# Two scans over 4096 tokens: z, the gate and the output product for a core's own 1024 tokens alone

## The chip, the cores and the metric

The kernel runs on the eight cores of one Trainium2 chip, one copy of the program on each, with no traffic between cores. The metric is the device time of the slowest core, in microseconds (us). Engines are called PE (TensorE), ACT (ScalarE), DVE (VectorE), POOL (GpSimd) and SP (the queue that issues most DMAs).

## The reference, cut to what matters

The layer normalises image tokens in a permuted order, runs one selective scan forward and one backward over them, gates each with silu(z), and puts the results back in the order of two more permutations:

```
x1 = permute(spiral_eye, x);  x2 = flip(x1)            # 4096 tokens of 256, batch of 2
m  = mamba(layernorm(x1 or x2))                          # one set of weights per direction
mamba(u): x, z = split(u @ in_proj)                      # 512 channels each
          x = silu(causal_conv4(x));  dt, B, C = split(x @ x_proj)
          delta = softplus(dt @ dt_w + dt_b)
          h = h * exp(delta * A) + delta * x * B[t]      # 16 states per channel, one token after another
          y = sum_s(h * C[t]) + D * x
          return (y * silu(z)) @ out_proj
out = conv_w @ concat(permute(despiral, m1), permute(despiral_r, m2)) + conv_b
```

The product with conv_w is folded into out_proj beforehand, so each direction gives 256 numbers a token, and the two directions' rows are added. A core puts out 1024 of one image's 4096 tokens. Since the scan runs through all tokens, each core computes x, delta, B, C and h for all 4096 tokens in both directions; z, the gate and the product with out_proj are needed only for the tokens that it puts out.

## The kernel before

**Units and steps.** A direction is cut into 8 chunks of 512 tokens; the 16 chunks of both directions are units 0 to 15. The 512 channels are four blocks of 128 partitions. A unit has 16 steps, and a step g = 16 n + s takes two of the 16 states for two channel blocks, which makes four (channel block, state) blocks of 128x512. Steps 0 to 7 of a unit are the first half of the channels, 8 to 15 the second.

**One step.** POOL multiplies u = delta x by B for all four blocks at once (L1109, into one of five buffers `hb`), ACT writes exp(delta A) into four PSUM banks (L987), DVE scans each block (L1168) and multiplies three of the four by C (L1174); POOL multiplies the fourth by C three steps later (L1061; in steps 1, 5, 9 and 13 of units 6 to 15 it takes two, `vector_blocks`). PE then turns the products and adds them up over the 16 states in PSUM (L679, `sum_block`, three steps after the scan). POOL may begin step g only when the sums of step g-5 are done. ACT writes the exponential of a block as soon as DVE has read that bank in the step before. B and C arrive over SP's queue, broadcast from `bc_scr`: B has two buffers (`load_b`, L551), C has four (`load_c`, L560). The same queue brings one piece of 512 KB of the permutation matrices in most steps (`load_piece`, L507).

**The products of a unit.** Beside the sums PE makes the products that prepare the next unit and finish the last one, in the order that the table `STEPS` writes by hand: `make` puts each into one of two PSUM banks in turn (`g_ps`), and `take` is ACT's copy out of that bank. A product waits until the product two before it was taken; where that was a step-size product (`d0` to `d3`), also until DVE has read it (`step_sizes`, L1147, steps 9 and 14). `x0`..`x3` (L628) and `c0`..`c3` (L638) are the input product and the convolution of the next unit, `proj` (L644) and `d0`..`d3` (L649) its B, C and step sizes; `z0`..`z3` (L628) the gate's product of this unit; `t0`..`t3` (L655) turn the summed y back to channels by tokens; `o0`, `o1` (L665) are the product with out_proj. `f` (L596) finds a tile's row numbers in a permutation matrix, `n` (L602) turns a tile of normalised tokens, `w` folds the weights.

PE and ACT work through their lists in order, so one that waits holds all behind it. In steps 10 and 15 ACT takes the products only in the step after (`LATE_STEPS`). At step 5 (`SILU_AFTER`) ACT loads another function table, applies silu to x of the next unit (L876) and z of the last one (L880), and loads the old table again (L1025). Sums of a half are copied out of PSUM at steps 10 and 2 (`take_sums`, L871). POOL multiplies y by silu(z) in four gates at steps 7 to 10 (`gate`, L1075), and ACT stores the result of 512 tokens by 256 to `tok_scr` (L800).

**Ends.** Ahead of unit 0 stand the first loads, the search for the first eight tiles' rows and their normalisation. In units 0 to 5 the other 24 tiles are found, gathered by POOL (`gather_x`, L1081), normalised and turned; units 6 to 13 find the rows of the output permutations. After unit 15 the last half is turned, gated on DVE and multiplied; POOL gathers the first direction's rows from `tok_scr` (L1139). Then come, in blocks of their own with a barrier after each, two programs for matrices that aren't permutations, which are jumped over here, and the epilogue: POOL gathers the second direction's rows (L1313), DVE adds both and the bias (L1347, L1349), ACT stores the output.

## Time and profile before

| | |
|---|---|
| time, median of 3 runs | 2017.71 us (2011.5 to 2093.59) |
| the profiled execution | 2013.04 us, span of its slowest core 2011.2 us |
| cores, first to last instruction | 1994.7 to 2011.2 us |
| busy, share of the span | POOL 87%, DVE 86%, ACT 76%, PE 74% |
| first scan, last product with C | 122.5 us, 1962.3 us |
| multiplying by B (L1109), 256 times | 4535 ns each |
| scan of a block (L1168), 1024 times | 1280 ns each |
| product with C on DVE (L1174), 1024 less POOL's | 677 ns each |
| exponential (L987), 1024 times | 684 ns each |
| DMA | 446.64 MB, 222 GB/s over the span |

The busy time of an engine says how full it is, not whether the end waits for it: that is read from who waits for whom. In a row of waits stand the engine and line that waited, what released it, the total in us, how often, and the longest. In a timeline row stand start and length in us, engine and line, output and inputs, and in brackets the idle time of the engine before it with its releaser. Consecutive instructions of an engine overlap by about 0.1 us in these rows.

### The profile page before, as it was taken

The numbers are of one execution on the slowest core, as the hardware profiler recorded it, in microseconds if no ns is written. First come the engines' busy times: TensorE is split into PE (matmuls) and PEld (weight loads), VectorE is DVE, ScalarE is ACT, GpSimd is POOL, SyncE is SP. The second block draws the span as 40 slices with busy tenths as digits, with TensorE's granted clock in tenths as the row PEclk, the third lists the DMA queues.
The fourth block names the chain that finished last, engine by engine and source line by source line (L and its number), as shares of the span: only waits on it lengthen the run. The fifth ranks groups of instructions, "written<-read, shape, count | busy, mean of one in ns | idle before, by whom it ended". The sixth has DMA issues, their size and how long they took to land. (4 is left out here: it accounts for less than half of the span.)

```text
span 2011.2 us, 26751 instructions; the slowest of 8 cores (1994.7 to 2011.2 us)
## 1 busy us (share of the span) xinstructions
PE 1489.7 (74%) x8290; PEld 1013.9 (50%) x8290; DVE 1723.3 (86%) x1915; ACT 1519.2 (76%) x3302; POOL 1756.3 (87%) x706
## 2 busy tenths in 40 slices
PE   1767698777879877776978777785978777786672
PEld 1334556555555555455555544554555554555462
DVE  0068789999998999989899989989899999989992
ACT  3467788787978878797877878887887878887660
POOL 0078699898989989999999999999999999999993
PEclk9978798887979888787988888898998888898786
DMA  9758667667776767768777778888877787877532
GB/s 266 246 166 274 190 202 240 212 225 236 239 240 205 239 210 237 235 221 253 218 236 222 240 222 234 250 227 240 232 219 232 231 227 239 252 235 219 167 126 80
DMA packets 135567, 446.64 MB, mean 222 GB/s; under 512 B 18896, under 2 KB 28368, under 8 KB 135408
## 3 DMA queue, kind: packets, MB, share of 16 engines
q1 hardware_dynamic: 117264, 418.37, 69.0%
q10 hardware_dynamic: 14304, 20.06, 3.1%
q0 software_dynamic: 3840, 6.32, 1.1%
q8 instruction: 72, 1.18, 0.2%
q14 instruction: 87, 0.71, 0.1%
HBM read 430.01 MB, written 14.68 MB: 221 GB/s over the span
## 5 line engine op out<-in xcount | busy, mean ns | idle before, releaser
L1109 POOL TENSOR_TENSOR arena<-arena 128x2048 f32<-128x2048 f32 x256 | 1161.0, 4535 | 99.6 <-PE y_ps L679 81.8
L1168 DVE TENSOR_TENSOR_SCAN da_ps<-da_ps,arena 128x512 f32<-128x512 f32 x728 | 908.6, 1280 | 101.4 <-ACT da_ps L987 94.5
L987 ACT ACTIVATE da_ps<-arena 128x512 f32<-128x512 f32 x1024 | 686.9, 684 | 24.6 <-ACT arena L791 6.9
L679 PE MATMUL y_ps<-arena 128*128 128x128 f32 x4096 | 564.8, 295 | 100.7 <-POOL arena L1061 97.4
L679 PEld LDWEIGHTS y_ps<-arena 128*128 128x128 f32 x4096 | 513.7, 153 | 216.6 <-POOL arena L1061 113.1
L1174 DVE TENSOR_TENSOR arena<-da_ps,arena 128x512 f32<-128x512 f32 x728 | 470.6, 677 | 9.7 <-DMA arena<-bc_scr 9.6
L1168 DVE TENSOR_TENSOR_SCAN arena<-da_ps,arena 128x512 f32<-128x512 f32 x296 | 371.7, 1268 | 28.1 <-ACT da_ps L987 28.0
L1061 POOL TENSOR_TENSOR arena<-arena 128x512 f32<-128x512 f32 (+1 forms) x256 | 369.5, 1443 | 6.4 <-ACT arena L848 6.4
L628 PE MATMUL g_ps<-arena 128*128 128x512 f32 x512 | 282.9, 698 | 84.6 <-DVE arena L1147 75.3
L638 PE MATMUL g_ps<-arena 128*128 128x512 f32 x512 | 230.2, 593 | 0.1
L628 PEld LDWEIGHTS g_ps<-arena 128*128 128x128 f32 x512 | 109.3, 226 | 203.0 <-issue 192.3
L825 ACT ACTIVATE arena<-arena 128x1024 f32<-128x1024 f32 x192 | 200.7, 1045 | 1.7 <-issue 1.7
L848 ACT ACTIVATE arena<-da_ps 128x2 f32<-128x2 f32 (+1 forms) x472 | 77.7, 165 | 145.5 <-DVE arena L1174 139.6
L596 PE MATMUL g_ps<-arena 128*128 128x2 bf16 x1536 | 52.6, 166 | 159.4 <-ACT arena L773 58.8
L638 PEld LDWEIGHTS g_ps<-arena 128*128 128x128 f32 x512 | 92.1, 189 | 94.0 <-issue 93.6
L596 PEld LDWEIGHTS g_ps<-arena 128*128 128x128 bf16 x1536 | 48.0, 103 | 177.1 <-ACT arena L773 63.1
L1081 POOL DMA_INDIRECT arena<-x_tok_dram,rows x32 | 31.6, 987 | 102.8 <-ACT arena L751 99.3
L665 PE MATMUL g_ps<-arena 128*128 128x256 f32 x512 | 118.7, 385 | 2.8 <-DVE arena L1228 1.5
L655 PE MATMUL g_ps<-arena 128*128 128x128 f32 x256 | 52.0, 341 | 75.1 <-ACT arena L745 66.8
L665 PEld LDWEIGHTS g_ps<-arena 128*128 128x128 f32 x512 | 96.4, 193 | 16.6 <-ACT arena L788 1.9
L855 ACT ACTIVATE arena<-arena 128x1 f32<-128x1 f32 (+1 forms) x256 | 49.2, 192 | 63.2 <-DVE arena L1168 63.2
L644 PE MATMUL g_ps<-arena 128*48 128x512 f32 x128 | 91.2, 879 | 4.5 <-ACT arena L773 4.2
(81 smaller groups left out, 1280.0 us busy)
## 6 DMA issues: line engine op xcount, KB each, us to landing
arena<-bc_scr SPq DMA_DIRECT2D x512, 512.0 KB, 5.8
arena<-spiral_dram SPq DMA_DIRECT2D x216, 512.0 KB, 7.9
arena<-despiral_dram SPq DMA_DIRECT2D x64, 512.0 KB, 7.9
tok_scr<-arena ACTq DMA_DIRECT2D x16, 512.0 KB, 8.4
xt_scr<-arena ACTq DMA_DIRECT2D x8, 512.0 KB, 9.9
arena<-xt_scr ACTq DMA_DIRECT2D x8, 512.0 KB, 6.2
arena<-in_proj_dram SPq DMA_DIRECT2D x2, 512.0 KB, 16.2
arena<-out_proj_dram SPq DMA_DIRECT2D x2, 512.0 KB, 12.4
```

Of the source, the lines that this page charges most:

```text
L596: m = nc.tensor.matmul(bank[:, 0:2], high, lay.places_bf[:, b], start=(b == 0), stop=(b == NT - 1))
L628: m = nc.tensor.matmul(bank, lay.w_in[:, k, col:col + P], moving, start=(k == 0), stop=(k == KD - 1))
L638: m = nc.tensor.matmul(bank, lay.conv_diag[:, j, a], x_pre[:, j, a:a + T], start=(a == 0), stop=(a == TAPS - 1))
L644: m = nc.tensor.matmul(bank[0:W + DTR], lay.w_proj[:, k], xs[n % 2][:, k], start=(k == 0), stop=(k == KI - 1))
L665: m = nc.tensor.matmul(bank[:, q * DIM:(q + 1) * DIM], yg[:, k, tok:tok + P], lay.w_out[n // NCH][:, k], start=(k == 0), stop=(k == KI - 1))
L679: m = nc.tensor.matmul(sums_at(q, b % KH), hb[g % RING][:, b, q * P:(q + 1) * P], ident, is_transpose=True, start=False, stop=last, skip_g ...
L825: nc.scalar.activation(piece, piece, ACT.Exp, scale=-3e38, accum_out=lay.zeros[:, p.cell:p.cell + 1]).then_inc(counted, 1)
L987: nc.scalar.activation(da_ps[:, b], delta(n, k), ACT.Exp, scale=a_neg[n // NCH][:, k, st:st + 1]).then_inc(da_ready, 1)
L1061: nc.gpsimd.tensor_tensor(h, h, c_bc[g % C_RING][:, T:].unsqueeze(1).to_broadcast([P, BLOCKS - first, T]), ALU.mult).then_inc(hc_pool, 1)
L1109: nc.gpsimd.tensor_tensor(hb[g % RING].rearrange("p (s k) t -> p s k t", s=2), both, rows_b, ALU.mult).then_inc(bu_ready, 1)
L1168: nc.vector.tensor_tensor_scan(h, da_ps[:, b], hb[g % RING][:, b], where[:, st, k:k + 1], ALU.mult, ALU.add).then_inc(scanned, 1)
L1174: nc.vector.tensor_tensor(hb[g % RING][:, b], da_ps[:, b], c_bc[g % C_RING][:, b // 2 * T:(b // 2 + 1) * T], ALU.mult).then_inc(hc_vector, 1)
```

## The change

z, gate and output product are no longer computed for all tokens. The normalised tokens of all 32 tiles are stored to `xn_scr` (128x256 each), the summed y of each half unit to `y_scr` (512 KB, `store_y`), both by SP. For each of the 16 tiles of 128 output rows (8 per direction) POOL gathers the tile's tokens from `xn_scr` (`gather_z`), PE turns them (`a`), ACT scales them, PE makes z with tokens on partitions (`z`). For the first direction's tiles, one per unit from unit 7 on, POOL then gathers the tile's y (`gather_y`, step 8), multiplies it by silu(z) (`gate`, step 11, 128x512), PE turns it (`y`, step 12) and makes the output product (`o`, step 14), and ACT copies that to `got`. The second direction's z are all made in unit 15; its y rows are gathered after the last store, gated on DVE, turned and multiplied after the last scan, and added to `got` plus bias. Gone are `z0`..`z3`, `t0`..`t3`, `o0`, `o1` of every unit, `LATE_STEPS`, the stores to `tok_scr` and the 60 gates on POOL. The ring of gathered tiles grows from 4 to 8. The load of x for units 8 to 15 moves from ACT's queue to SP's. All four parts of the program now stand in one block, and the parts for other matrices behind one condition at its end.

The function `pool_two` replaces the constant `POOL_TWO`; it returns no steps for units 0 to 5 and (1, 5, 9, 13) for the others.

```diff
...
-X_RING = 4
+X_RING = 8
...
-STEPS = {0: [("x0", 1), ("x1", 1)], 1: [("x2", 1), ("x3", 1)], 2: [("c0", 1)], 3: [("c1", 1)],
-         4: [("c2", 1), ("t2", -1), ("t3", -1)], 5: [("c3", 1), ("z0", 0)], 6: [("z1", 0), ("z2", 0)], 7: [("proj", 1)],
-         8: [("d0", 1), ("d1", 1)], 10: [("z3", 0)], 11: [("o0", -1)], 12: [("o1", -1)], 13: [("d2", 1), ("d3", 1)],
-         15: [("t0", 0), ("t1", 0)]}
+STEPS = {0: [("x0", 1), ("x1", 1)], 1: [("x2", 1), ("x3", 1)], 2: [("c0", 1)], 3: [("c1", 1)], 4: [("c2", 1)], 5: [("c3", 1)],
+         7: [("proj", 1)], 8: [("d0", 1), ("d1", 1)], 13: [("d2", 1), ("d3", 1)]}
 MAKE = (2, 0, 9, 0)
-LATE_MAKE = (0, 0, 9, 0)
-LATE_STEPS = (10, 15)
 
 GRAB = (0, 0, 1, 9)
-GRAB_LATE = (1, 9, 0, 0)
...
-POOL_TWO = (1, 5, 9, 13)
...
+
+def pool_two(n):
+
+    return () if n < GATHER_UNITS else (1, 5, 9, 13)
 
 
 def vector_blocks(g):
     n, s = divmod(g, STEPS_PER_UNIT)
-    return BLOCKS - 2 if n >= GATHER_UNITS and s in POOL_TWO else BLOCKS - 1
+    return BLOCKS - 2 if s in pool_two(n) else BLOCKS - 1
...
+def after_scan_products():
+    at = {}
+    for e in range(NTO):
+        at.setdefault((NCH - 1 + e) * STEPS_PER_UNIT + 14, []).append(("a", e))
+        at.setdefault((NCH - 1 + e) * STEPS_PER_UNIT + 15, []).append(("z", e))
+        at.setdefault((NCH + e) * STEPS_PER_UNIT + 12, []).append(("y", e))
+        at.setdefault((NCH + e) * STEPS_PER_UNIT + 14, []).insert(0, ("o", e))
+    for i in range(NTO):
+        at.setdefault(LAST * STEPS_PER_UNIT + SECOND_FROM + i, []).append(("a", NTO + i))
+        at.setdefault(LAST * STEPS_PER_UNIT + SECOND_FROM + i + 1, []).insert(0, ("z", NTO + i))
+    return at
+
+
+POST_AT = after_scan_products()
+
+Z_ROWS_AT = {(NCH - 1 + e) * STEPS_PER_UNIT + 11 if e < NTO else LAST * STEPS_PER_UNIT + SECOND_FROM + e - NTO - 1: e
+             for e in range(OUTS)}
+Y_ROWS_AT = {(NCH + e) * STEPS_PER_UNIT + 8: e for e in range(NTO)}
+GATE_AT = {(NCH + e) * STEPS_PER_UNIT + 11: e for e in range(NTO)}
+
+STORE_X_AT = {FIND_AT[i] + 8: i for i in range(EARLY_TILES, NT)}
+STORE_Y_LOW, STORE_Y_HIGH, LOAD_X = 15, 7, 12
...
+        def program(engine, part):
+            scan[part](engine)
+            engine.wait_ge(perm_set, 1)
+            good = engine.value_load(perm[0:1, 1:2], min_val=0, max_val=1)
+            with engine.If(good == 0):
+                engine.wait_ge(out_st, 16 * NTO)
+                gathered = engine.value_load(perm[0:1, 0:1], min_val=0, max_val=1)
+                with engine.If(gathered == 0):
+                    dense[part](engine)
+                    engine.wait_ge(dense_out, 16)
+                    again[part](engine)
+                    engine.wait_ge(again_out, 16 * HALVES * UNITS)
+                rest[part](engine)
...
+        def store_x(i):
+            sp.wait_ge(xn_done, i + 1)
+            sp.dma_start(xn_scr[i * P:(i + 1) * P, :], lay.x_tok[:, i % X_RING]).then_inc(xn_st[i % TC], 16)
+
+        def store_y(n, half):
+            sp.wait_ge(y_out, 2 * (HALVES * n + half + 1))
+            cols = slice(KH * P * half, KH * P * (half + 1))
+            sp.dma_start(y_scr[n * T:(n + 1) * T, cols].rearrange("(q p) c -> p q c", p=P), y_tok).then_inc(y_st, 16)
+
+        def load_x_in(m):
+
+            sp.wait_ge(made, took("x3", m - 2))
+            if not again:
+                sp.wait_ge(xt_out, 16 * NCH)
+            sp.dma_start(x_in[m % 2], xt_scr[m if m < NCH else UNITS - 1 - m].rearrange("p (k n) -> p k n", k=KD)
+                         ).then_inc(x_ld[m % 2], 16)
...
+                if g in STORE_X_AT:
+                    store_x(STORE_X_AT[g])
+            n, s = divmod(g, STEPS_PER_UNIT)
+            if s == STORE_Y_LOW:
+                store_y(n, 0)
+            if n and s == STORE_Y_HIGH:
+                store_y(n - 1, 1)
+            if s == LOAD_X and n + 2 < UNITS and from_scratch(n + 2):
+                load_x_in(n + 2)
         load_c(UNITS * STEPS_PER_UNIT - 1)
+        if not again:
+
+            sp.wait_ge(summed, UNITS * STEPS_PER_UNIT)
+            sp.dma_start(lay.bias, t["bias"].to_broadcast([P, DIM])).then_inc(bias_ld, 16)
+        store_y(LAST, 1)
+        if not again:
+            for i in range(NTO):
+                sp.wait_ge(out_ready, i + 1)
+                sp.dma_start(t["out"][i * P:(i + 1) * P, :], lay.out_sb[:, i]).then_inc(out_st, 16)
+            sp.wait_ge(out_st, 16 * NTO)
...
+            elif kind == "a":
+
+                pe.wait_ge(rows_got[n % X_RING], 16 * ((NT + n) // X_RING + 1))
+                for h in range(KD):
+                    m = nc.tensor.transpose(bank[:, h * P:(h + 1) * P], lay.x_tok[:, n % X_RING, h * P:(h + 1) * P], ident)
+            elif kind == "z":
+                pe.wait_ge(weights.z_ld, 16 * (n // NTO + 1))
+                pe.wait_ge(taken, took("a", n))
+                for k in range(KD):
+                    m = nc.tensor.matmul(bank, lay.z_turned[:, k], lay.w_in[:, k, DIN:], start=(k == 0), stop=(k == KD - 1))
+            elif kind == "y":
+                pe.wait_ge(gated, n + 1)
+                for k in range(KI):
+                    m = nc.tensor.transpose(bank[:, k * P:(k + 1) * P], lay.y_rows[:, k * P:(k + 1) * P], ident)
+            elif kind == "o":
+                pe.wait_ge(taken, took("y", n))
+                for k in range(KI):
+                    m = nc.tensor.matmul(bank[:, 0:DIM], lay.y_turned[:, k], lay.w_out[0][:, k], start=(k == 0), stop=(k == KI - 1))
...
+            for i in range(NTO + 1):
+                if i < NTO:
+
+                    pe.wait_ge(last_gated, i + 1)
+                    if i >= BLOCKS:
+                        pe.wait_ge(last_taken, i - BLOCKS + 1)
+                    for k in range(KI):
+                        m = nc.tensor.transpose(da_ps[:, i % BLOCKS, k * P:(k + 1) * P], lay.last_rows[:, i, k * P:(k + 1) * P], ident)
+                    m.then_inc(last_made, 1)
+                if i:
+                    e = i - 1
+                    pe.wait_ge(last_taken, e + 1)
+                    if e >= 2:
+                        pe.wait_ge(out_ready, e - 1)
+                    else:
+
+                        pe.wait_ge(y_out, 2 * HALVES * UNITS)
+                    for k in range(KI):
+                        m = nc.tensor.matmul(y_ps[:, e % 2, 0:DIM], lay.last_turned[:, e, k], lay.w_out[1][:, k],
+                                             start=(k == 0), stop=(k == KI - 1))
+                    m.then_inc(last_product, 1)
...
+            if kind == "a" and n:
+                act.wait_ge(made, took("z", n - 1))
+            if kind == "z" and 0 < n < NTO:
+                act.wait_ge(gated, n)
+            if kind == "z" and n >= NTO:
+                act.wait_ge(counted, NEYE * PIECES)
+            if kind == "y" and n:
+                act.wait_ge(made, took("o", n - 1))
...
+            elif kind == "a":
+                for h in range(KD):
+                    a = nc.scalar.activation(lay.z_turned[:, h], bank[:, h * P:(h + 1) * P], ACT.Identity,
+                                             bias=lay.gb[:, KD + h:KD + h + 1], scale=lay.gb[:, h:h + 1])
+            elif kind == "z":
+                a = nc.scalar.activation(lay.z_first if n < NTO else lay.z_second[:, n - NTO], bank, ACT.Copy)
+            elif kind == "y":
+                a = nc.scalar.activation(lay.y_turned.rearrange("p k n -> p (k n)"), bank, ACT.Copy)
+            elif kind == "o":
+                a = nc.scalar.activation(lay.got[:, n], bank[:, 0:DIM], ACT.Copy)
...
-            if half and i == 0:
-                act.wait_ge(made, took("t1", n))
-            elif n and i == 0:
-                act.wait_ge(made, took("t3", n - 1))
+            if i == 0 and n + half:
+                act.wait_ge(y_st, 16 * (HALVES * n + half))
...
-                if front and s == SILU_AFTER:
-                    silu_x(n + 1)
-                    if n:
-                        silu_z(n - 1)
+                if s == SILU_AFTER and (front or not again):
+                    if front:
+                        silu_x(n + 1)
+                    if not again and n >= NCH:
+                        silu_z(n - NCH)
...
+            act.wait_ge(taken, took("z", OUTS - 1))
+            nc.scalar.activation(lay.z_second, lay.z_second, ACT.Silu).then_inc(silu_z_done, 1)
+            for i in range(NTO):
+                act.wait_ge(last_made, i + 1)
+                nc.scalar.activation(lay.last_turned[:, i].rearrange("p k n -> p (k n)"), da_ps[:, i % BLOCKS],
+                                     ACT.Copy).then_inc(last_taken, 1)
...
+        def gather_z(e):
+            i = NT + e
+            at = i if e < NTO else NEYE + e - NTO
+            pool.wait_ge(rows_ready, rows_done(i))
+            for slot in range(TC):
+                pool.wait_ge(xn_st[slot], 16 * (NT // TC))
+            pool.wait_ge(made, took("n", i - X_RING) if e < X_RING else took("a", e - X_RING))
+            pool.indirect_dma_start(lay.x_tok[:, e % X_RING], None, xn_scr,
+                                    bass.IndirectOffsetOnAxis(ap=rows[:, at:at + 1], axis=0)).then_inc(rows_got[e % X_RING], 16)
+
+        def gather_y(e):
+
+            pool.wait_ge(y_st, 16 * HALVES * NCH)
+            pool.wait_ge(rows_ready, rows_done(NT + e))
+            if e:
+                pool.wait_ge(made, took("y", e - 1))
+            pool.indirect_dma_start(lay.y_rows, None, y_scr[0:L],
+                                    bass.IndirectOffsetOnAxis(ap=rows[:, NT + e:NT + e + 1], axis=0)).then_inc(y_got, 16)
+
+        def gate(e):
+            pool.wait_ge(y_got, 16 * (e + 1))
+            pool.wait_ge(silu_z_done, e + 1)
+            nc.gpsimd.tensor_tensor(lay.y_rows, lay.y_rows, lay.z_first, ALU.mult).then_inc(gated, 1)
...
-                if n and 0 <= s - GATE_AFTER < KI:
-                    gate(n - 1, s - GATE_AFTER)
                 if not again:
+                    if g in Z_ROWS_AT:
+                        gather_z(Z_ROWS_AT[g])
+                    if g in Y_ROWS_AT:
+                        gather_y(Y_ROWS_AT[g])
+                    if g in GATE_AT:
+                        gate(GATE_AT[g])
...
+            pool.wait_ge(y_st, 16 * HALVES * UNITS)
             for i in range(NTO):
-                pool.indirect_dma_start(lay.got[0][:, i], None, tok_scr[0:L],
-                                        bass.IndirectOffsetOnAxis(ap=rows[:, NT + i:NT + i + 1], axis=0)
-                                        ).then_inc(got_ld[i], 16)
+                at = NT + NTO + i
+                pool.indirect_dma_start(lay.last_rows[:, i], None, y_scr,
+                                        bass.IndirectOffsetOnAxis(ap=rows[:, at:at + 1], axis=0)).then_inc(rows_got[i % X_RING], 16)
+            pool.wait_ge(bias_ld, 16)
+            pool.wait_ge(taken, took("o", NTO - 1))
+            nc.gpsimd.tensor_tensor(lay.got, lay.got, lay.bias.unsqueeze(1).to_broadcast([P, NTO, DIM]), ALU.add
+                                    ).then_inc(biased, 1)
...
+            dve.wait_ge(silu_z_done, NTO + 1)
+            for i in range(NTO):
+                dve.wait_ge(rows_got[i % X_RING], 16 * ((NT + OUTS + i) // X_RING + 1))
+                nc.vector.tensor_tensor(lay.last_rows[:, i], lay.last_rows[:, i], lay.z_second[:, i], ALU.mult
+                                        ).then_inc(last_gated, 1)
+            dve.wait_ge(biased, 1)
+            for i in range(NTO):
+                dve.wait_ge(last_product, i + 1)
+                nc.vector.tensor_tensor(lay.out_sb[:, i], y_ps[:, i % 2, 0:DIM], lay.got[:, i], ALU.add).then_inc(out_ready, 1)
...
```

## Rows read from the trace of the kernel before

**Rows 1.** Windows: start:end, length, busy us (count) per engine, granted clock, DMA share, GB/s.

```profile
484.00:601.70 117.70, 93.14 (x555) 63.47 (x554) 109.53 (x125) 94.72 (x218) 109.18 (x46) 0.85 0.74 230
836.60:953.80 117.20, 90.58 (x473) 61.47 (x473) 105.22 (x114) 95.25 (x204) 110.30 (x46) 0.85 0.76 230
1293.90:1407.60 113.70, 87.53 (x482) 59.62 (x481) 105.35 (x113) 91.88 (x191) 107.74 (x40) 0.88 0.82 231
1857.60:1961.70 104.10, 69.08 (x376) 57.08 (x374) 101.33 (x109) 68.15 (x144) 98.01 (x39) 0.80 0.45 145
```

**Rows 2.** Waits inside unit 3: engine, line, releaser: us in total, times, longest.

```profile
PE g_ps L655 <- ACT arena L745: 7.7, 1, 7.7
...
DVE da_ps L1168 <- ACT da_ps L987: 5.9, 4, 3.6
...
POOL arena L1109 <- PE y_ps L679: 5.3, 1, 5.3
...
ACT arena L871 <- PE y_ps L679: 4.2, 2, 3.8
...
DVE arena L1168 <- ACT da_ps L987: 1.6, 2, 1.2
```

**Rows 3.** Waits inside unit 10.

```profile
DVE da_ps L1168 <- ACT da_ps L987: 4.3, 2, 4.2
...
POOL arena L1109 <- issue: 3.2, 2, 2.8
...
DVE arena L1174 <- DMA arena<-bc_scr: 2.2, 3, 1.8
...
DVE arena L1168 <- ACT da_ps L987: 1.2, 1, 1.2
```

**Rows 4.** Instructions by line: shapes, count, busy us, mean ns of one, idle before and releasers.

```profile
L1109 POOL TENSOR_TENSOR arena<-arena 128x2048 f32<-128x2048 f32 x256 | 1161.0, 4535 | 99.6 <-PE y_ps L679 81.8 <-issue 13.6 <-DMA arena<-bc_scr 3.3
...
L1075 POOL TENSOR_TENSOR arena<-arena 128x512 f32<-128x512 f32 x60 | 76.1, 1269 | 0.0
...
L788 ACT ACTIVATE arena<-g_ps 128x512 f32<-128x512 f32 x64 | 34.5, 584 | 1.5 <-PE g_ps L655 1.5
...
L880 ACT ACTIVATE arena<-arena 128x2048 f32<-128x2048 f32 x16 | 30.4, 1902 | 0.0
```

**Rows 5.** Timeline of the tail, all engines: start, us, engine, line, output, inputs.

```profile
1961.59 0.67 DVE L1174 TENSOR_TENSOR arena<-da_ps,arena 128x512 f32<-128x512 f32 x1
...
1965.78 1.09 ACT L871 ACTIVATE arena<-y_ps 128x512 f32<-128x512 f32 x2 [3.32 <-PE y_ps L679]
...
1970.46 9.41 PE L665 MATMUL g_ps<-arena 128*128 128x256 f32 x32 [1.51 <-DVE arena L1228]
...
1980.54 0.37 ACTq L800 DMA_DIRECT2D tok_scr<-arena  x1
1994.94 0.34 SPq L1292 DMA_DIRECT2D arena<-bias_dram  x1
...
1997.51 0.95 POOL L1313 DMA_INDIRECT arena<-tok_scr,rows  x1 [0.27 <-issue]
...
2008.63 0.43 DVE L1349 TENSOR_TENSOR arena<-arena 128x256 f32<-128x256 f32 x1
```

**Rows 6.** Timeline of step 14 of unit 3, VectorE and ScalarE.

```profile
590.36 1.41 DVE L1147 SCALAR_TENSOR_TENSOR arena<-g_ps,arena 128x512 f32<-128x512 f32 x2
...
589.01 1.30 ACT L987 ACTIVATE da_ps<-arena 128x512 f32<-128x512 f32 x2
```

**Rows 7.** DMA issues over the run: line, count, KB each, median us to landing.

```profile
arena<-bc_scr SPq DMA_DIRECT2D x512, 512.0 KB, 5.8
...
tok_scr<-arena ACTq DMA_DIRECT2D x16, 512.0 KB, 8.4
```

**Rows 8.** TensorE alone in two windows at the start of unit 4: length, busy, clock.

```profile
602.90:608.10 5.20, 5.20 (x11) 0.67 0.43 148
609.80:613.40 3.60, 3.60 (x12) 1.00 0.82 209
```

## What the change should do to the time, worked out ahead of it

> **What bounds the kernel now.** I read the busy time of each engine over one unit first, then the waits inside such a unit, then the chain of the tail. A window there is cut from the first scan of a unit to the first scan of the next [rows 1]. Unit 3 takes 117.70 us with VectorE busy for 109.53 and GpSimd for 109.18; unit 10 takes 113.70 with 105.35 and 107.74. So two engines run almost level, neither is full, and a unit is VectorE's work plus about 8 us in which it waits. Units 1 to 5 are like unit 3 (from 484.0 to 836.6 three units take 352.6 us), units 7 to 14 like unit 10 (903.8 us for eight, from 953.8 to 1857.6, 113.0 each). TensorE and ScalarE have spare time, but they stand in order and make VectorE wait.
>
> In unit 3 VectorE waits 5.9 and 1.6 us for ScalarE's exponentials, 3.6 us of it at once [rows 2]. That one is the silu of step 5: two table loads and the silu of x and of z stand between two exponentials. The others start on TensorE, which stands 7.7 us before a turned sum (t1, L655), until ScalarE has emptied the bank; the sums queued behind it come late, GpSimd waits 5.3 us for them and ScalarE's copy of sums (L871) 4.2 us. In unit 10 the silu costs 4.2 us, the late sums at step 2 cost 1.2, a late load of C 2.2 us of VectorE, a late load of B most of GpSimd's 3.2 [rows 3].
>
> **The change, part by part.** The sum is made against the profiled execution: 2013.0 us, span 2011.2. The median of the runs shown, 2017.7, lies 4.7 above it.
>
> *GpSimd.* Four gates per unit go, 1.27 us each [rows 4]: 5.1 us. Early units get nothing back, 109.2 falls to 104.1. Units 8 to 14 get two gathers per unit, 1.22 us each by the distance of two gathers in the tail (0.95 and 0.27 idle, [rows 5]), and one gate of 1.27: 107.7 - 5.1 + 3.7 = 106.3. GpSimd stays below VectorE plus its waits, so I count nothing for it directly; if VectorE lost all waits, GpSimd would be the bound of late units at 106.3. The block split that the title names adds nothing: for units below 6 the new function gives no steps with two blocks, for later ones the same four steps as before.
>
> *Early units, 1 to 5.* From step 5 go the silu of z (1.90 us) and one copy of z (0.58 us, like the copy of a turned sum) [rows 4]: 2.5 of the 3.6 us. With t0, t1 and the products o gone, nothing makes TensorE stand at the end of a unit, and the copies queued behind n at step 12 start earlier. Of the other 7.5 - 3.6 = 3.9 us of waits I take 3.1 as gone and 0.8 as kept, because n and the step-size products still alternate with ScalarE's copies. 5.6 us per unit, 28 in all; bounds 2.5 (only the silu) and 7.1 (all but what is left of the silu). What is late next is the silu of x with its two table loads. Unit 6 has 12 us of idle VectorE time, and GpSimd is busy 110.3 of its 117.2 us [rows 1], which falls to 105.2. I take half of the idle time, 6 us. Unit 0 had no gates and no silu of z: 2 us for its z and t products.
>
> *Units 7 to 14.* The silu and copy leave (2.5), a silu of 512 columns comes back (about 0.65, nearest the 0.58 of a copy that wide): 1.85. The wait from late sums goes, 1.2. The waits for B and C stay, since a 512-KB store per unit becomes two. **A new wait** appears at step 14: products o and a take over the two banks of the step-size products, so TensorE makes them only when VectorE has read these; ScalarE stands before them, with the last exponential of that step behind it. In unit 3 ScalarE has issued that step's last exponentials by 589.01 + 1.30, while VectorE reads the banks from 590.36 to 591.77 [rows 6]. The first bank is free at 591.1, o needs some 1.2 us (four matmuls at 0.29, [rows 5]) and its copy 0.4, the held exponential 0.7: 593.4, against 593.0, one scan after the second read, where VectorE wants it. With a handover or two on the way I take 0.8 us; bounds 0 and 3 (the copy of a, before the next step's exponentials, adding fully). Net 2.25 us, eight units: 18. The other new copies, a (2 x 0.4), z, y, some 2 us a unit, lie in ScalarE's idle time, 113.7 - 91.9 [rows 1]; without it they would cost their length. ScalarE's removed copies are worth 5 us more there, and cost nothing now.
>
> *Unit 15.* GpSimd loses 5.1 us and gets eight gathers of z, one of y, one gate: 9 x 1.22 + 1.27 = 12.3, net 7.2. It has 6.1 us idle in that window [rows 1], mostly behind its last step. TensorE also stands in order before each gathered tile, issued one step ahead, and ScalarE before its copy. I take 6 us; bounds 1 (7.2 less 6.1) and 12.
>
> *The stores on SP.* Two y stores a unit, 32 small stores of normalised tiles and the loads of x go through SP's queue, each some 0.4 us of issue. The conditions they wait for (sums copied at step 10 and 2, stores at 15 and 7) are met steps earlier; queued behind are the loads of B and C, for which GpSimd and VectorE wait. I count zero; rival D prices it.
>
> *The tail.* Now: last product with C ends at 1962.3, the sums are out at 1966.9, the last result store is issued at 1980.5, the epilogue begins at 1994.9, the last add ends at 2009.1 [rows 5]. Afterwards the steps are: store of y seen at 1970.4 (0.4 issue and 3.1 to land, an estimate: 512 KB at unit 10's 231 GB/s is 2.3 us, and nothing else runs; 8.4 is what such a store takes among others, [rows 7]); eight gathers to 1980.2; GpSimd adds the bias over 128x2048, 4.54 like its other product of that size [rows 4], to 1984.7. There TensorE, which had two banks for its products, stands at the third. Six products of 1.2 us and four groups of turns of 1.0 follow: 1995.9. The last add and store take 2.5 (2008.63 to the end at 2011.2), then the jump over the unused program is left, a third of the 14.4 us from 1980.5 to 1994.9, which held the store and three jumps: 4.8. End 2003.2, so 8 us gained; bounds 3 and 13.
>
> **Sum:** 2 + 28 + 6 + 18 - 6 + 8 = 56. 2013 - 56 = **1957 us**.
>
> **TensorE's clock.** After its stand of 7.7 us [rows 2] TensorE made x0 and x1 at a mean granted clock of 0.67, between its levels of 1.2 and 2.4 GHz, in 5.2 us, and x2 and x3 at 1.00 in 3.6 [rows 8]. So 1.6 us per pair hang on what it did before. Against any effect on the end: in unit 15 it was busy 69 of 104 us at a clock of 0.80, and VectorE still 101.3 of 104.1 [rows 1]. I count zero. The Trainium skill, page TensorE: Matmul & The Clock Gate, section Part 1, says that a throttled clock is the default state and activity releases it; by that rule less work for TensorE means more of it at 1.2 GHz, which is rival C.
>
> **Rivals.**
> A, more comes back: all waits but 1.1 us of the silu go early (7.1 x 5 = 35), 9 in unit 6, 38 in units 7 to 14, -1 in unit 15, 13 in the tail, 3 in unit 0: 97, 1916 us. For it: nearly every early wait traces back to a removed product. 0.12.
> B, late units give nothing: B and C loads, with DMA engines busy 0.82 of unit 10 [rows 1], eat the 18 us, and unit 15 costs 12: 56 - 18 - 6 = 32, 1981 us. For it: the 2.2 and 3.2 us are DMA waits already. 0.18.
> C, TensorE stays at 1.2 GHz after its pauses: the eight x and conv products of a unit are four pairs, 6.4 us more; half of it in front of VectorE, over 14 units, is 45: 2002 us. 0.10.
> D, slower: the three transfers of 512 KB that SP now sends per unit (two stores, one load of x) each hold the next load of B by d. GpSimd's spare time covers some 6.5 us a unit (8 early, 4.9 late), so a unit loses 3d - 6.5; over 15 units this eats the 56 us at d = 3.4. At d = 5.8, the landing of such a load [rows 7], it is 164 us: 2121. Against it: a piece of 512 KB already goes out on SP in nearly every step and B still lands in 5.8. Half a megabyte at unit 10's 231 GB/s is 2.3 us, below the point. The Trainium skill, page DMA: Bandwidth & Descriptors, section Queues, rings and completion order, says that descriptors of one queue's ring are consumed in order, while a DMA engine takes turns between queues; moving stores from ACT's queue to SP's therefore sets them ahead of B, which no row here shows. 0.08.
> The forecast keeps 0.52, with a range of its own of 1938 to 1974.
>
> **Numbers.** About 2% (1977 us against the median) is what a measurement of this kernel tells from no change. Faster: nearly all of the forecast and A, a little of B: 0.66. Slower: D and a remainder, 0.09. The rest is within, 0.25. The range 1912 to 1995 takes in A, B and half of C, and leaves out D.
>
> **What would show it.** Right: units 1 to 5 near 112 us, 7 to 14 near 111; VectorE's wait at step 5 about 1.1 early and 2.4 late; no stand of TensorE at the end of early units; a ScalarE wait for TensorE of 1 to 3 us at step 14 from unit 7 on; unit 15 near 110; from last scan to end 41 us. Wrong: B landing above 9 us with GpSimd waiting at steps 8 and 0 (D), x copies waiting for TensorE at 0.5 to 0.67 of the clock (C), late units still at 113 (B).

## The result, and the profile after

The changed kernel takes 2005.3 us (median of 11 runs, 1999.5 to 2009.6), the kernel before 2013.1 beside it (11 runs); the ratio is 0.9957, 95% interval 0.9939 to 0.9975. Some runs are slower because the cores of one die show a lower granted clock (two of those 11, at 2094 and 2102 us): they are in no ratio and in none of the experiments' times. So the change gained 0.4%, some 9 us, where 56 were forecast, and 2005 lies above the range's end of 1995.

First the windows of the units that answer to [rows 1], same columns, on the slowest core of the profiled execution (span 2003.6 us):

```profile
477.00:588.40 111.40, 82.27 (x490) 57.74 (x488) 108.92 (x125) 88.37 (x205) 104.23 (x43) 0.82 0.85 250
812.50:927.30 114.80, 74.94 (x394) 51.73 (x395) 105.48 (x115) 89.10 (x192) 107.56 (x42) 0.75 0.82 240
1274.50:1388.90 114.40, 78.28 (x433) 54.03 (x432) 105.15 (x113) 87.68 (x188) 105.26 (x39) 0.81 0.78 239
1848.00:1957.50 109.50, 72.40 (x365) 55.58 (x364) 101.92 (x109) 67.40 (x154) 105.59 (x45) 0.80 0.51 159
```

Unit 3 fell from 117.7 to 111.4 us, with VectorE's work almost as it was (109.5 and 108.9): what went is waiting. Unit 6 fell by 2.4. Unit 10 *rose* from 113.7 to 114.4 though VectorE, ScalarE, GpSimd and TensorE all have less to do in it. Unit 15 rose from 104.1 to 109.5 with GpSimd busy for 105.6.

By parts, as the mean of all eight cores of the two profiled executions (each part cut at a first scan, as in the prediction):

| part | before | after | gain | forecast |
|---|---|---|---|---|
| start to first scan | 120.1 | 122.2 | -2.1 | 0 |
| unit 0 | 124.3 | 125.5 | -1.2 | 2 |
| units 1 to 5, each | 117.6 | 111.5 | 30.3 in all | 28 |
| unit 6 | 115.8 | 113.1 | 2.8 | 6 |
| unit 7 | 112.7 | 110.4 | 2.2 | 18 for units 7 to 14 |
| units 8 to 13, each | 112.7 | 116.1 | -20.5 in all | |
| unit 14 | 111.4 | 111.9 | -0.5 | |
| unit 15 | 104.1 | 110.1 | -6.0 | -6 |
| last scan to end | 49.7 | 46.5 | 3.2 | 8 |

The gain of the early units is there, and units 8 to 13 give two thirds of it back. The waits inside unit 3 that are left, against [rows 2] (engine, line, releaser, us in total, times, longest):

```profile
POOL arena L1267 <- PE y_ps L809: 5.3, 3, 2.0
...
DVE da_ps L1334 <- ACT da_ps L1132: 2.3, 2, 1.3
```

VectorE's waits for exponentials fell from 5.9 and 1.6 us to 2.3. GpSimd's single wait of 5.3 us for sums became three short ones, and no wait of VectorE in this unit is for GpSimd. Inside unit 10, against [rows 3], stand rows that were not there before:

```profile
PE g_ps L727 <- DMA arena<-despiral_dram: 7.8, 2, 6.4
POOL arena L1267 <- PE y_ps L809: 6.9, 2, 4.9
...
PE g_ps L761 <- issue: 6.2, 1, 6.2
DVE da_ps L1334 <- ACT da_ps L1132: 5.8, 4, 2.4
...
ACT arena L939 <- PE g_ps L761: 4.8, 1, 4.8
...
DVE arena L1334 <- ACT da_ps L1132: 3.3, 2, 3.0
ACT arena L941 <- PE g_ps L791: 3.0, 1, 3.0
```

TensorE waits for a DMA at the search `f` (L727), ScalarE then for `proj` (L941), in step 7. TensorE waits for the start of `o` (L761), ScalarE for its end (L939), and GpSimd 4.9 us for sums, in steps 14 and 15. VectorE stands behind both. The timeline at step 7 of unit 10 (start, length, engine, line, output, input, idle time before and its releaser):

```profile
1322.92 0.38 PE L727 MATMUL g_ps<-arena 128*128 128x2 bf16 x8 [6.38 <-DMA arena<-despiral_dram]
...
1323.23 5.08 PE L791 MATMUL g_ps<-arena 128*48 128x512 f32 x8
...
1328.40 0.59 ACT L941 ACTIVATE arena<-g_ps 48x512 f32<-48x512 f32 x1 [3.00 <-PE g_ps L791]
...
1329.64 0.69 ACT L1132 ACTIVATE da_ps<-arena 128x512 f32<-128x512 f32 x1
...
1330.46 1.29 DVE L1334 TENSOR_TENSOR_SCAN da_ps<-da_ps,arena 128x512 f32<-128x512 f32 x1 [2.32 <-ACT da_ps L1132]
```

The last piece of the permutation matrix lands at 1322.9. TensorE had stood at the search for 6.4 us, and `proj`, next in its order, starts at 1323.2. ScalarE stands 3.0 us at the copy of `proj` with the exponential of step 8 behind it, and VectorE's next scan begins 2.3 us late, the one after it 0.8. And at step 14:

```profile
1375.02 1.40 DVE L1313 SCALAR_TENSOR_TENSOR arena<-g_ps,arena 128x512 f32<-128x512 f32 x2
...
1375.87 3.75 PE L761 MATMUL g_ps<-arena 128*128 128x256 f32 x8 [6.21 <-issue]
...
1379.65 0.39 ACT L939 ACTIVATE arena<-g_ps 128x256 f32<-128x256 f32 x1 [4.78 <-PE g_ps L761]
...
1379.93 0.69 ACT L1132 ACTIVATE da_ps<-arena 128x512 f32<-128x512 f32 x1
...
1380.65 1.28 DVE L1334 TENSOR_TENSOR_SCAN arena<-da_ps,arena 128x512 f32<-128x512 f32 x1 [3.03 <-ACT da_ps L1132]
...
1382.38 4.55 POOL L1267 TENSOR_TENSOR arena<-arena 128x2048 f32<-128x2048 f32 x1 [4.93 <-PE y_ps L809]
```

VectorE reads the two banks of step sizes from 1375.0; `o` starts at 1375.9, when the first is free, and takes 3.75 us. ScalarE's copy of `o` (L939) waits until then, the held exponential follows, VectorE's scan is 3.0 us late. The sums behind `o` are late too, and GpSimd's next step starts at 1382.4.

### The profile page after: what moved, and what is told of

The parts are those of the page before. It is cut to its first block, busy times and chain, and to the rows that moved or that the text cites. A ratio compares the mean times of both kernels' runs of the same rounds, so it can differ in the third digit from the quotient of the medians.

```text
span 2003.6 us, 25102 instructions; the slowest of 8 cores (1983.0 to 2003.6 us)
## 1 busy us (share of the span) xinstructions
PE 1381.6 (69%) x7554; PEld 950.0 (47%) x7554; DVE 1726.9 (86%) x1911; ACT 1451.3 (72%) x3214; POOL 1711.2 (85%) x671
## 4 chain that ended last, share of the span: by engine, by line
POOL 26%; DMA 19%; issue 18%; PE 16%; DVE 12%; ACT 6%; SPq 1%; POOLq 0%; DVEq 0%; ACTq 0%
POOL arena L1267 16%; DMA arena<-bc_scr 12%; DVE da_ps L1334 6%; POOL arena L1198 6%; PE y_ps L809 5%; DMA arena<-despiral_dram 4%; DVE arena L1340 4%; PE g_ps L791 3%; PE g_ps L796 2%; POOL arena L1207 2%; ACT da_ps L1132 2%; PE g_ps L785 2%; DMA arena<-spiral_dram 2%; PE g_ps L761 1%; DVE arena L1313 1%
## 5 line engine op out<-in xcount | busy, mean ns | idle before, releaser
L809 PE MATMUL y_ps<-arena 128*128 128x128 f32 x4096 | 598.0, 307 | 230.6 <-POOL arena L1198 230.6
L809 PEld LDWEIGHTS y_ps<-arena 128*128 128x128 f32 x4096 | 542.7, 160 | 343.8 <-POOL arena L1198 249.8
L785 PE MATMUL g_ps<-arena 128*128 128x512 f32 x512 | 248.1, 631 | 3.4 <-ACT arena L924 3.4
L727 PE MATMUL g_ps<-arena 128*128 128x2 bf16 x1536 | 52.6, 165 | 141.5 <-DMA arena<-despiral_dram 70.5
L785 PEld LDWEIGHTS g_ps<-arena 128*128 128x128 f32 x512 | 98.1, 201 | 108.6 <-issue 103.5
L775 PE MATMUL g_ps<-arena 128*128 128x512 f32 x256 | 130.3, 657 | 14.7 <-ACT arena L924 12.8
L727 PEld LDWEIGHTS g_ps<-arena 128*128 128x128 bf16 x1536 | 49.9, 102 | 155.5 <-DMA arena<-despiral_dram 72.0
L823 PE MATMUL y_ps<-arena 128*128 128x128 f32 x512 | 91.7, 353 | 43.8 <-ACT arena L1020 43.8
L796 PE MATMUL g_ps<-arena 16*128 16x512 f32 x128 | 99.9, 920 | 27.4 <-ACT arena L941 24.0
L823 PEld LDWEIGHTS y_ps<-arena 128*128 128x128 f32 x512 | 86.5, 262 | 53.0 <-issue 53.0
L775 PEld LDWEIGHTS g_ps<-arena 128*128 128x128 f32 x256 | 52.1, 214 | 72.7 <-issue 54.6
```

Source lines behind the costliest of these rows:

```text
L775: m = nc.tensor.matmul(bank, lay.w_in[:, k, col:col + P], moving, start=(k == 0), stop=(k == KD - 1))
L785: m = nc.tensor.matmul(bank, lay.conv_diag[:, j, a], x_pre[:, j, a:a + T], start=(a == 0), stop=(a == TAPS - 1))
L796: m = nc.tensor.matmul(bank, lay.w_dt[W:W + DTR, j * P:(j + 1) * P], proj[W:W + DTR], start=True, stop=True)
L809: m = nc.tensor.matmul(sums_at(q, b % KH), hb[g % RING][:, b, q * P:(q + 1) * P], ident, is_transpose=True, start=False, stop=last, skip_g ...
L823: m = nc.tensor.matmul(sums_at(q, k), xs[n % 2][:, at, q * P:(q + 1) * P], lay.skip_diag[n // NCH][:, at], start=(k == 0 and q % 2 == 0), ...
```

## The experiments

Theory S: the wait at step 7 is one of order. The piece lands later, relative to the scans, than TensorE's list assumes, and `proj` stands behind the search. Theory O: the wait at step 14 is that of `o` for a bank of step sizes. Rivals: Q, the stores on SP's queue make loads late; C, TensorE's clock. The runs come from four rounds. In these the kernel before took 2014.6 to 2016.8 us (means), in the main one 2013.1, so a difference of 4 us between a run and the changed kernel's 2005.3 says nothing. Lengths of units are means over all eight cores; idle times of an engine are those of the slowest core, where nothing else is said.

**Search behind proj.**

```diff
-mine += [("f", i) for i, at in FIND_AT.items() if at == g and s in (7, 15)]
+mine += [("f", i) for i, at in FIND_AT.items() if at == g and (s == 15 or s == 7 and n < GATHER_UNITS)]
...
-mine += [("f", i) for i, at in FIND_AT.items() if at == g and s not in (7, 15)]
+mine += [("f", i) for i, at in FIND_AT.items() if at == g and not (s == 15 or s == 7 and n < GATHER_UNITS)]
```

> The changed kernel with one edit: in step 7 of units 6 to 13 TensorE searches the tile's rows (f) after proj, not ahead of it. Theory S (the last piece of the matrix lands after TensorE has come to it, and proj stands in order behind f, with ScalarE's exponentials behind the copy of proj): VectorE's waits of 3.4 and 0.9 us at steps 7 and 8 go in seven units, steps 7 and 8 fall from 17.7 to 13.8 us, 7 x 4 = 28 us, about 1977 us. Rival Q (the y stores make SP's queue late, and the piece is only where it is first seen): GpSimd, which waits 1.9 us for B at step 7, then holds VectorE instead, at most 8 us come back, 1997 us or more.

Measured: 1981.1 us, ratio 0.9826 (0.9794 to 0.9858), 24 us below the changed kernel; units 8 to 13 take 113.9 us instead of 116.1, unit 6 takes 110.2 instead of 113.1. The windows of step 5, of steps 7 and 8 and of steps 14 and 15 of unit 8, VectorE alone (start and end, length, busy, then the granted clock, the DMA engines' busy share and GB/s), first of the changed kernel:

```profile
1072.60:1080.90 8.30, 5.96 (x7) 0.97 0.94 250
1087.50:1105.60 18.10, 13.44 (x16) 0.82 0.71 223
1138.90:1156.40 17.50, 14.46 (x17) 0.72 0.72 258
```

and of this run:

```profile
1060.90:1069.30 8.40, 6.01 (x8) 0.96 0.97 267
1075.80:1090.10 14.30, 13.24 (x16) 0.53 0.80 248
1123.50:1140.90 17.40, 14.36 (x16) 0.71 0.65 226
```

Steps 7 and 8 became 3.8 us shorter in this unit, 3.6 of them waiting; on the mean of all cores, units 8 to 13, they lost 2.5 us of waiting. Steps 14 and 15 lost none. Theory S holds, and unit 6's missing gain had the same cause: VectorE's 3.6 us at its steps 7 and 8 (mean of all cores) went too.

**Products off the banks of step sizes.**

```diff
-        at.setdefault((NCH - 1 + e) * STEPS_PER_UNIT + 14, []).append(("a", e))
-        at.setdefault((NCH - 1 + e) * STEPS_PER_UNIT + 15, []).append(("z", e))
+        at.setdefault((NCH - 1 + e) * STEPS_PER_UNIT + 15, []).append(("a", e))
+        at.setdefault((NCH + e) * STEPS_PER_UNIT, []).append(("z", e))
...
-        at.setdefault((NCH + e) * STEPS_PER_UNIT + 14, []).insert(0, ("o", e))
+        at.setdefault((NCH + e) * STEPS_PER_UNIT + 15, []).insert(0, ("o", e))
```

> The changed kernel with one edit: o and a move from step 14 to step 15 and z to step 0 of the next unit, so that neither o nor a takes over a bank that VectorE still has to read as a step size. Theory O (o waits for that bank, ScalarE stands at o's copy with exponentials behind it): VectorE's 3.0 us at step 14 fall to 0.4, GpSimd's 4.9 us at step 15 to under 1, seven units (8 to 14), 18 us, about 1987 us. Rival C (o is long because TensorE runs at half its clock after standing, 3.75 us at 0.50): the same product then holds ScalarE as long in step 15, VectorE waits 2 us there, about 2001 us.

Measured: 1992.5 us, ratio 0.9901 (0.9865 to 0.9938), 13 us below the changed kernel instead of 18. In units 8 to 13 VectorE's idle time of 2.9 us at step 14 is gone, but 3.5 us stand at step 15, where there were none: there `o` comes behind the search of step 15, whose piece is late as well, and ScalarE stands at both. So the bank was not the whole of it. Unit 14, which has no search, kept the gain: 108.1 us instead of 111.9.

**Both.** Both diffs together.

> Both edits of the two runs before. If S and O are two separate causes, their gains add up: late units from 116.2 to about 109.6 us, 46 us off, 1959 us. If GpSimd (106 us busy in a late unit, besides its waits for B) is the next bound, late units stop near 111.5 us and 32 us come off, 1973 us. If Q holds, 1995 us.

Measured: 1967.9 us, ratio 0.9761 (0.9701 to 0.9821), 37 us below the changed kernel; late units (8 to 13) take 110.8. The gains (24 and 13) add up. Not all of the 46 came: 2.6 us of VectorE's waiting were left at step 15.

**Store later.**

```diff
-STORE_Y_LOW, STORE_Y_HIGH, LOAD_X = 15, 7, 12
+STORE_Y_LOW, STORE_Y_HIGH, LOAD_X = 15, 9, 12
```

> The changed kernel with one edit: the store of a unit's second half of y stands in SP's list at step 9 instead of step 7, behind the pieces that the search of step 7 needs. Theory Q (the store ahead of the last piece makes it late): the piece, which lands 8 to 10.5 us after its issue, lands some 2 us earlier, TensorE's wait at f falls from 6.4 to 4.5 us, 7 x 1.7 = 12 us off, 1993 us. Theory S with the piece late because GpSimd now runs closer ahead of VectorE: the store matters little, within 3 us of 2005.

Measured: 1997.2 us, ratio 0.9906 (0.9869 to 0.9942), 8 us below the changed kernel, between the two. The slowest cores alone don't show where it comes from (VectorE idle for 3.4 us at step 7, 3.2 in the changed kernel). The mean of all eight does, and it is where Q puts it: VectorE's idle time at step 7 of units 8 to 13 falls from 3.0 to 2.3 us, and these units from 116.1 to 115.3; in unit 6 it falls from 2.7 to 0.8, and the unit from 113.1 to 111.0. `proj` starts 0.8 us after the first scan of step 7 instead of 1.6. The piece lands 8.2 us after its issue instead of 9.4 (means over the 20 and 18 last pieces of units 8 to 12 whose landing is recorded). So Q has a share: the store ahead of the piece is some 8 of the 24 us, and the rest of the wait stays.

**The stall put back.**

```diff
...
+    if not again and GATHER_UNITS <= n < LAST:
+        nc.scalar.activation(lay.junk, xs[n % 2].rearrange("p k n -> p (k n)"), ACT.Silu).then_inc(junked, 1)
     nc.scalar.preload_act_table_set("natural_log_exp_and_others")
```

> The changed kernel with a silu over 128x2048 put back at step 5 of units 6 to 14 (its result is used by nothing): the stall that the change took away. Theory S says that this stall was cover for the load of the last piece: VectorE's wait at step 5 grows from 2.4 to 4.3 us, its wait at step 7 falls from 3.4 to about 1.5, and units 7 to 13 stay within 1 us of 116. Rival (the late piece is due to the stores and the queue alone, and the stall was a plain loss): units grow by 1.9 us, the whole by 17 us.

Measured: 2003.7 us (one run), units 8 to 13 at 115.9 us (116.1 without it). Step 5, steps 7 and 8, and steps 14 and 15 of unit 8:

```profile
1065.90:1076.30 10.40, 6.07 (x8) 0.88 0.95 264
1082.80:1098.20 15.40, 13.33 (x16) 0.85 0.61 197
1131.50:1149.00 17.50, 14.44 (x17) 0.70 0.71 227
```

Step 5 grew from 8.3 to 10.4 us and steps 7 and 8 shrank from 18.1 to 15.4: nine more silus of 1.9 us cost nothing. On the mean of all cores, units 8 to 13, VectorE waits 1.8 us more at step 5 and 1.9 less at step 7. Unit 14, which has no search, grew by 0.9. The stall that the change took away had been the time in which the piece landed.

**The same in the kernel before.**

```diff
-nc.scalar.activation(zs[n % 2], zs[n % 2], ACT.Silu).then_inc(silu_z_done, 1)
+nc.scalar.activation(zs[n % 2][:, 0, 0:1], zs[n % 2][:, 0, 0:1], ACT.Silu).then_inc(silu_z_done, 1)
```

> The kernel before, which leaves out the silu of z but for one column (its gate then multiplies by z, not by silu(z)), 1.9 us of ScalarE's stall at step 5 of each unit, and nothing else. Theory S (late units hide the last piece of the search behind this stall): units 1 to 5, whose searches at step 7 are those of tiles loaded earlier, fall by 1.9 from 117.6 to about 115.7; units 8 to 13 give back less than half of it, 112.7 to 112.0 or more, VectorE getting a new wait at steps 7 and 8; about 1999 us. Rival (the stall is a plain loss in all units): units 8 to 13 fall to 110.8, about 1985 us.

Measured: 1998.6 us (one run); units 1 to 5 at 116.0 us (117.6), units 8 to 13 at 112.0 (112.7). Units 3 and 10, columns as in [rows 1]:

```profile
482.30:597.70 115.40, 89.43 (x554) 61.34 (x553) 109.53 (x125) 92.51 (x218) 109.20 (x46) 0.88 0.76 233
1284.70:1397.90 113.20, 88.95 (x481) 60.10 (x480) 105.04 (x113) 90.11 (x190) 107.75 (x40) 0.86 0.79 231
```

Of 1.7 us less stall at step 5 units 8 to 13 keep 0.7, and VectorE now waits 1.3 us at step 7 and 0.9 at step 8 (0 and 0.2 before; units 8 to 12, slowest cores; on the mean of all cores 1.1 and 0.8 against 0 and 0.6). Unit 14, which has no search, keeps all of it: it fell by 1.7 us. So the order was a limit in the kernel before too, without the new stores and products.

**Products in steps of their own.** With the search behind `proj`, gather and gate in steps 9 and 10, and:

```diff
+        at.setdefault((NCH - 1 + e) * STEPS_PER_UNIT + 11, []).append(("a", e))
+        at.setdefault((NCH - 1 + e) * STEPS_PER_UNIT + 12, []).append(("z", e))
+        at.setdefault((NCH + e) * STEPS_PER_UNIT + 11, []).insert(0, ("y", e))
+        at.setdefault((NCH + e) * STEPS_PER_UNIT + 12, []).insert(0, ("o", e))
```

> The changed kernel with the search behind proj (as in the first run) and the four new products in steps without other work of theirs: y and a in step 11, o and z in step 12, with gather and gate two and one step earlier. No product stands behind a search and none takes over a bank of step sizes. Theory O: VectorE's 3.0 us at step 14 go and do not come back at step 15, where they came back when o stood behind the search of step 15; 7 x 2.6 = 18 us below the first run's 1981, about 1963 us. Rival C (o holds ScalarE wherever it stands, since TensorE has stood before it and runs at half clock): 2 us per unit come back at steps 11 to 13, about 1977 us.

Measured: 1961.1 us, ratio 0.9736 (0.9696 to 0.9777), 2 us off the expectation of theory O; units 8 to 13 take 109.7. The rows of `o` and of its copy by line (shapes, count | busy us, mean ns of one | idle before, releaser), of the changed kernel and of this run:

```profile
L761 PE MATMUL g_ps<-arena 128*128 128x256 f32 x64 | 28.5, 623 | 43.9 <-issue 43.9
...
L939 ACT ACTIVATE arena<-g_ps 128x256 f32<-128x256 f32 x8 | 3.1, 383 | 32.4 <-PE g_ps L761 32.4
```

```profile
L761 PE MATMUL g_ps<-arena 128*128 128x256 f32 x64 | 15.5, 384 | 3.0 <-ACT arena L937 3.0
...
L939 ACT ACTIVATE arena<-g_ps 128x256 f32<-128x256 f32 x8 | 3.0, 369 | 0.5 <-PE g_ps L761 0.5
```

Eight `o` take 28.5 us of TensorE in step 14 and 15.5 in step 12, and ScalarE's waits for them fall from 32.4 us to 0.5. So `o` was slow as well as late, and this run changed both at once; the next one leaves it slow.

**Products ahead of the search.** As in the second run, with the search behind `proj`, and the two lists of step 15 exchanged:

```diff
+            if s == 15:
+                mine += POST_AT.get(g, [])
             mine += [("f", i) for i, at in FIND_AT.items() if at == g and (s == 15 or s == 7 and n < GATHER_UNITS)]
...
+            if s != 15:
+                mine += POST_AT.get(g, [])
```

> Search behind proj, o and a in step 15 ahead of that step's search, z in step 0 of the next unit: off the banks of step sizes, behind no search, but right after the 6 us in which TensorE stands in step 14. Order alone: o is in no one's way there, units 8 to 13 take 109.7 us as with the products in steps 11 and 12, VectorE waits under 0.5 us at step 15. Clock (rival C): o takes 3.5 us at half clock, 0.64 us a matmul, as in the run behind the search, against 1.9 us in step 12; ScalarE stands 1 to 2 us at its copy, VectorE waits 1 to 2 us at step 15, units near 111 us.

Measured: 1952.4 us (one run); units 8 to 13 take 108.9, VectorE waits 0.25 us at step 15. The rows of `o` and its copy:

```profile
L764 PE MATMUL g_ps<-arena 128*128 128x256 f32 x64 | 25.8, 573 | 24.7 <-issue 24.7
...
L942 ACT ACTIVATE arena<-g_ps 128x256 f32<-128x256 f32 x8 | 2.9, 366 | 0.0
```

Eight `o` take 25.8 us, nearly as long as in step 14, and ScalarE waits for none of it. Here order decides: the slow product costs nothing where nobody stands behind it.

**All edits together.** The run with products in steps 11 and 12, and:

```diff
+def late_search(n, p):
+    return n >= GATHER_UNITS and p[0] == "f"
...
-    return () if n < GATHER_UNITS else (1, 5, 9, 13)
+    return () if n < GATHER_UNITS else () if n == LAST else (1, 5, 9, 13)
...
-            nc.gpsimd.tensor_tensor(lay.got, lay.got, lay.bias.unsqueeze(1).to_broadcast([P, NTO, DIM]), ALU.add
+            nc.vector.tensor_tensor(lay.got, lay.got, lay.bias.unsqueeze(1).to_broadcast([P, NTO, DIM]), ALU.add
```

> The run above, and three more edits in other stretches: searches of units 6 to 13 stand behind all the sums of their step (and are taken last by ScalarE); in unit 15 VectorE multiplies three blocks by C in every step; in the tail VectorE, not GpSimd, adds the bias, ahead of its gates. If unit 15 is bound by GpSimd, it falls from 109.5 to about 105.5 us; if the add on GpSimd is what holds the first result of the tail (1981.9 in the changed kernel, gates of 2.15 us each beside it), the stretch from last scan to end falls from 46 to 40 us; late units lose the sums' wait, 0.5 us each. Together 1963 - 4 - 6 - 4 = 1949 us. If GpSimd is the next bound of late units, at about 110 us, 1956 us. If unit 15 hangs on the gathers' landing instead, it stays at 109.

Measured: 1950.8 us, ratio 0.968 (0.9636 to 0.9724), as expected in sum, not in parts. Units 8 to 13 fell by 0.5 us. Unit 15 came to 107.7 us, where the run with products in steps 11 and 12 had 108.1, not to 105.5: giving VectorE four more products of 0.6 us makes its own work 104.1, and GpSimd still holds it for 3.0 us at steps 8 to 10. The tail fell from 46.9 to 43.0 us, not to 40. Units 7 and 0 make up for it (2.3 and 1.7 us shorter); no edit touches unit 0, so its 1.7 us are scatter. The tail's timeline:

```profile
1910.86 2.29 DVE L1395 TENSOR_TENSOR arena<-arena 128x2048 f32<-128x2048 f32 x1 [5.33 <-DMA arena<-bias_dram]
...
1924.95 0.69 DVE L1400 TENSOR_TENSOR arena<-arena 128x512 f32<-128x512 f32 x1 [0.70 <-DMA arena<-y_scr,rows]
...
1926.57 0.69 DVE L1400 TENSOR_TENSOR arena<-arena 128x512 f32<-128x512 f32 x1 [0.93 <-DMA arena<-y_scr,rows]
1927.18 0.75 DVE L1405 TENSOR_TENSOR arena<-y_ps,arena 128x256 f32<-128x256 f32 x2
```

The gates take 0.69 us each again (5.24 for the one beside GpSimd's add, below), but VectorE does all eight ahead of the first result, and the last one waits for the last gather.

**Blocks to GpSimd early, results between gates.**

```diff
-    return () if n < GATHER_UNITS else () if n == LAST else (1, 5, 9, 13)
+    return (1, 9) if n < GATHER_UNITS else () if n == LAST else (1, 5, 9, 13)
...
+                for e in (i - 3,) if i < NTO - 1 else range(i - 3, NTO):
+                    if e >= 0:
+                        dve.wait_ge(last_product, e + 1)
+                        nc.vector.tensor_tensor(lay.out_sb[:, e], y_ps[:, e % 2, 0:DIM], lay.got[:, e], ALU.add).then_inc(out_ready, 1)
```

> The run with all edits together, and two more. In units 0 to 5 GpSimd multiplies two of the four blocks by C in steps 1 and 9 (one in all others), where VectorE is busy 108.9 of 111.4 us and GpSimd 103.8. In the tail VectorE adds a result tile after each further gate instead of after all eight. Theory V (an early unit is now VectorE's work plus the one stall of the silu): two blocks of 0.6 us go, units 1 to 5 fall from 111.6 to 110.4 us, 6 us. Tail: results come out while the rows are still gathered, from last scan to end 43 to 37 us, 6 us. Together 1951 - 12 = 1939 us. Rival: GpSimd's smaller lead lets the loads of B and the sums through, early units stay at 111.5, 1945 us.

Measured: 1938.8 us, ratio 0.9626 (0.9593 to 0.9658), the fastest version. Units 1 to 5 take 110.8 us (110.4 expected): VectorE's work fell by 1.2 us in unit 3, its waits grew by some of that. The tail takes 40.3 (37 expected), so part of the 12 us lies elsewhere.

**First stores later.** The four stores ahead of SP's loop moved to its step 2.

> The changed kernel with the stores of the first four normalised tiles moved from ahead of SP's loop to its step 2, where the next four stand. Theory: they stand ahead of the first loads of B and C, for which the first step waits, and make the first scan late: mean start over the cores from 122.2 us back to 120.5, unit 0 from 125.5 to 124.5. Rival: the start varies with the load on the chip only, 122 +- 0.6, unit 0 as it was.

Measured: 2004.8 us (one run), mean start 122.0 us, unit 0 127.0. The stores are not what delays the start, and the 3 us lost there and in unit 0 stay unexplained; in the two profiled executions cores start their first scan anywhere between 116 and 128 us.

## Why the prediction was wrong

**Early units: right.** 30 us against 28. The waits named (late sums, the silu) went, and what is left is the silu of x, 1.4 us of VectorE's idle time at step 5 (1.1 forecast), and 1.2 us at step 13, as before. That the silu of z was 1.6 of the 6.1 us per unit is shown by the run that leaves it out; that the other 4.5 come from t and o no longer holding TensorE is read from the waits that vanished, not shown by a run.

**Units 7 to 14: the step that failed.** Forecast 18 us gained, measured 19 lost, 37 of the 48 us that are missing. The two gains that were summed came: on the mean of all cores, units 8 to 13, VectorE's wait at step 5 fell by 1.9 us (1.85 forecast), those at steps 0 and 2 by 1.4 (1.2). Against them stand 3.4 us more at steps 7 and 8, which the sum did not have, and 2.8 more at step 14, where it had 0.8. Over units 7 to 14 the first is 23 us, the second 14 beyond the forecast. So two steps of the reasoning failed, and a term that was put at zero.

The first is "The silu and copy leave (2.5) ...: 1.85", counted as gain in full. The prediction asked what is late next once the stall goes, and named the silu of x and the loads of B and C, but not the piece for TensorE's search. It took the overlap of that load with the stall for nothing. In before no row of waits shows it at step 7, because another wait lay on top; TensorE in unit 10 of before (timeline up to 1345.0, which cuts `proj` off):

```profile
1341.27 1.28 PE L596 MATMUL g_ps<-arena 128*128 128x2 bf16 x32 [4.33 <-ACT arena L773]
1342.47 2.80 PE L644 MATMUL g_ps<-arena 128*48 128x512 f32 x3
```

The search started 4.3 us late for ScalarE's copy of z (L773), and its last piece, which landed at 1342.1, was waited out under that and under the silu. The change takes both away. With less stall VectorE came closer to what SP loads at GpSimd's pace: SP issues the piece only after GpSimd's step 6, and that ends 5.4 us ahead of VectorE's step 6 before and 3.1 after (units 8 to 12). The piece also takes longer to land, 9.4 us after its issue in unit 10 (7.1 before), 9.4 on the mean of units 8 to 12 (7.5); 1.2 of these 1.9 us go when the store moves behind it. So "The stores on SP. ... I count zero" failed as well, by some 8 us, and through the piece, not through B. The run with the search behind `proj` gave 24 us back, and the run with the stall put back lost nothing.

The second is the new wait at step 14. Place and chain were right (bank, `o`, its copy, the held exponential), the size was not: 0.8 us was taken, 3.0 came, the upper bound, which the prediction had for another reason (the copy of a). The term that was mis-sized is "o needs some 1.2 us (four matmuls at 0.29)". The row counts instructions: 32 for sixteen products [rows 5], so `o` has eight, 2.35 us at that rate. And after its stand TensorE ran slower still, 3.75 us. With 3.75 in place of 1.2 the prediction's chain ends 2.95 us after VectorE wants the exponential. The clock in the two windows, TensorE alone (window, length, busy, granted clock):

```profile
1369.65:1375.87 6.22, 0.01 (x2) 0.50 1.04 389
1375.87:1379.62 3.75, 3.75 (x9) 0.50 0.91 326
```

**Rival C** was turned down for costing VectorE nothing, with the chance of 0.10. TensorE did stand more (its busy time in unit 10 fell from 87.5 to 78.3 us, the clock from 0.88 to 0.81), and at 0.50, its level of 1.2 GHz, it made the one product that ScalarE stood behind. At the 1.94 us that `o` takes in step 12 the same chain would end 1.1 us late, so some 1.8 of the 3.0 us at step 14 are the clock's; that is an estimate from these rows, no run shows it. The Trainium skill, page TensorE: Matmul & The Clock Gate, section Part 1, says that throttled is the default and activity releases it; the trace agrees here, 0.50 after 6.2 us of standing, and eight `o` took 28.5 us there and 15.5 in step 12. For the x and convolution products, on which the prediction hung this rival, ScalarE has no wait in unit 10. But the run with `o` slow (25.8 us) and nobody behind it had shorter late units (108.9 us) than the one with `o` quick (109.7): the clock says why `o` is slow; what that costs hangs on who stands behind it.

**Rivals B and D.** B (late units give nothing, 1981) had the right units and too mild a result, since it knew no way in which they could lose. D (stores on SP hold B): loads of B and C land in 6.3 us (median of 512) against 5.8 [rows 7], and GpSimd waited 1.7 us for B in unit 10. Moving one store by two steps gave 8 us, but what it held was the piece: on all cores VectorE's waits at step 7 of units 8 to 13 end with ScalarE. **A** asked for 35 us early, of which 30 came, and for 38 in units 7 to 14, which lost 19.

**Unit 15: right**, 6.0 us lost. GpSimd is busy 105.6 of 109.5 us, and all of VectorE's waits there are for it:

```profile
DVE da_ps L1334 <- POOL arena L1267: 7.6, 9, 2.7
```

**The tail** came to 46 us instead of 41. Up to GpSimd's add each time is within a us (first gather 7.3 us after the last product with C, 8.1 forecast; add done 22.1 after it, 22.4 forecast). Then:

```profile
1957.47 0.66 DVE L1340 TENSOR_TENSOR arena<-da_ps,arena 128x512 f32<-128x512 f32 x1
...
1965.39 1.04 POOL L1302 DMA_INDIRECT arena<-y_scr,rows  x1 [5.69 <-DMA y_scr<-arena]
...
1974.24 1.43 POOL L1302 DMA_INDIRECT arena<-y_scr,rows  x1 [0.30 <-issue]
...
1975.53 6.45 DVE L1395 TENSOR_TENSOR arena<-arena 128x512 f32<-128x512 f32 x3 [0.68 <-DMA arena<-y_scr,rows]
...
1975.69 4.52 POOL L1306 TENSOR_TENSOR arena<-arena 128x2048 f32<-128x2048 f32 x1
...
1981.89 0.74 DVE L1400 TENSOR_TENSOR arena<-y_ps,arena 128x256 f32<-128x256 f32 x2
...
1982.45 3.75 PE L864 MATMUL y_ps<-arena 128*128 128x256 f32 x8 [4.53 <-DVE arena L1400]
...
1997.77 0.43 DVE L1400 TENSOR_TENSOR arena<-y_ps,arena 128x256 f32<-128x256 f32 x1 [1.31 <-PE y_ps L864]
```

VectorE's gates, about 0.7 us each until then, end at 1982.0: of the 6.45 us of the last three the first alone takes 5.24, as long as GpSimd's add runs beside it. So the third product starts 1.9 us later than forecast. From there to the last add it takes 15.3 us, 11.2 forecast. The products, taken at 1.2 us by the same misread count of instructions, take 3.75 us (the third, at a granted clock of 0.50 after a stand of 4.5 us), 2.63 and then 1.9 each; the turns, taken at 1.0, take 0.6 but for the first.

**The block split** (`pool_two`) gives every unit the steps that it had, as said; there was nothing to measure.

## What to carry to other kernels

A stall of one engine is also cover for whatever another engine or a transfer does meanwhile. Before counting its removal as gain, list every transfer and every in-order wait that now ends inside it, and ask whether they end before the work behind them is due; the cheap test is to put the stall back and see that nothing is lost. In an in-order list, what waits for memory belongs behind what others wait for: moving the search and four products within TensorE's list (with their gather and gate), with nothing computed less, was worth 44 us here, five times what leaving out the work had brought.

## What the runs showed of the hardware that was not expected

A VectorE product of two SBUF operands, 128x512, took 5.24 us (1975.53 to 1980.77) where its neighbours take 0.69, beside a GpSimd add of 128x2048 that ran from 1975.69 to 1980.21 in its usual 4.52:

```profile
1975.53 5.24 DVE L1395 TENSOR_TENSOR arena<-arena 128x512 f32<-128x512 f32 x1 [0.68 <-DMA arena<-y_scr,rows]
```

It is no single case. In the nine profiled kernels that leave this add on GpSimd, on all eight cores of each, one gate is stretched (3.8 to 5.7 us) and ends 0.56 us after the add, while the add takes 4.51 to 4.54. With the add on VectorE no gate took more than 0.75. The wait shows as busy time of VectorE, not as idle time. The Trainium skill, page SBUF — State Buffer, section Who interferes with whom, says that a VectorE instruction with two SBUF inputs contends with a GpSimd instruction that reads SBUF, and that the order of issue decides who blocks. The traces agree that one waits out the other. By the recorded starts the order did not decide: in 49 of the 72 the gate is recorded first (here by 0.16 us), in 23 the add, and the gate waited in all of them. Whether these starts are the order of issue no run shows. In the loop VectorE's scans and products read one operand from PSUM and show no such stretch (1.25 to 1.29 and 0.66 to 0.69 us over the whole run).
